# Feed-forward residual split into a scaling on ScalarE and an addition on VectorE or GpSimd, with a newly made instruction order

**Profile.** One profiled execution on the slowest core, in us unless ns is written; L12 is line 12 of the kernel. 1 busy time (PEld: TensorE's weight loads), 2 busy tenths in 40 slices (PEclk: granted clock), 3 DMA queues, 4 the chain that ended last, 5 costly groups with the idle time before them and its releaser, 6 DMA issues.

```text
span 175.2 us, 4316 instructions
## 1 busy us (share of the span) xinstructions
PE 162.6 (93%) x1454; PEld 123.0 (70%) x1454; DVE 141.9 (81%) x534; ACT 115.5 (66%) x220; POOL 92.5 (53%) x165
## 2 busy tenths in 40 slices
PE   6996789788999979999999999999999999999992
PEld 2592436575577857877588889678877886878891
DVE  0599999999899999974799993599848996868770
ACT  3766140165695559899979696667796588489181
POOL 2063186977622635780770298637944764852600
PEclk9999889999999999999999999999999999999998
DMA  5970000000000000000000000000000010110011
GB/s 147 343 313 7 0 0 4 0 0 0 6 2 0 2 4 0 6 0 0 4 0 0 4 0 4 2 0 4 0 2 4 0 32 4 60 34 0 11 55 60
DMA packets 5317, 4.86 MB, mean 28 GB/s; under 512 B 432, under 2 KB 4784, under 8 KB 5296
## 3 DMA queue, kind: packets, MB, share of 16 engines
q1 hardware_dynamic: 5152, 4.37, 7.6%
q10 hardware_dynamic: 144, 0.22, 0.3%
HBM read 3.54 MB, written 1.05 MB: 26 GB/s over the span
## 4 chain that ended last, share of the span: by engine, by line
PE 66%; DVE 19%; POOL 7%; issue 5%; ACT 2%; DVEq 0%; POOLq 0%
PE bank L765 9%; PE bank L738 9%; PE bank L718 9%; PE bank L703 4%; PE bank L784 4%; PE bank L750 4%; PE bank L637 4%; DVE stats L1151 3%; PE bank L684 3%; PE bank L756 3%; PE bank L646 3%; PE bank L807 2%; DVE x L1172 2%; PE bank L707 2%; PE bank L822 2%
## 5 line engine op out<-in xcount | busy, mean ns | idle before, releaser
L1270 DVE SCALAR_TENSOR_TENSOR work<-bank,picked 128x512 bf16<-128x512 f32 (+1 forms) x72 | 42.2, 621 | 3.3 <-PE bank L718 3.0
L930 ACT ACTIVATE work<-bank 128x1024 bf16<-128x1024 bf16 x32 | 32.5, 1030 | 11.2 <-PE bank L738 11.2
L1031 POOL TENSOR_TENSOR work<-grown,picked 128x512 bf16<-128x512 f32 x24 | 24.5, 1040 | 19.3 <-ACT grown L923 10.7
L738 PE MATMUL bank<-ident_b,work 128*128 128x128 bf16 x352 | 26.4, 219 | 1.0 <-DVE work L1270 1.0
L1003 POOL TENSOR_SCALAR rstd<-moments 128x4 f32<-128x4 f32 x24 | 7.0, 292 | 37.3 <-DVE moments L1156 36.9
L738 PEld LDWEIGHTS bank<-ident_b,work 128*128 128x128 bf16 x352 | 21.6, 98 | 6.6 <-DVE work L1270 2.4
L718 PE MATMUL bank<-up_w,xl 128*128 128x512 bf16 (+1 forms) x96 | 26.1, 362 | 0.0
L1151 DVE BATCH_NORM_STATS2 stats<-x 128x6 f32<-128x128 f32 x96 | 21.9, 279 | 4.7 <-DMA x<-in_u 4.6
L892 ACT ACTIVATE xn<-x,rstd 128x128 f32<-128x128 f32 x34 | 14.4, 488 | 16.0 <-POOL rstd L1012 16.0
L765 PE MATMUL bank<-down_w,work 128*128 128x128 bf16 x352 | 24.2, 219 | 0.5 <-ACT work L930 0.5
L765 PEld LDWEIGHTS bank<-down_w,work 128*128 128x128 bf16 x352 | 21.6, 98 | 3.3 <-ACT work L930 0.7
(11 more groups left out here) (125 smaller groups left out, 321.4 us busy)
## 6 DMA issues: line engine op xcount, KB each, us to landing
x<-in_u SPq DMA_DIRECT2D x4, 256.0 KB, 4.9
out<-x SPq DMA_DIRECT2D x8, 128.0 KB, 1.8
pack_up<-in_up SPq DMA_DIRECT2D x1, 704.0 KB, 7.8
pack_down<-in_down SPq DMA_DIRECT2D x1, 704.0 KB, 9.1
pack_ssm<-in_ssm SPq DMA_DIRECT2D x1, 320.0 KB, 6.2
pack_attention<-in_attention SPq DMA_DIRECT2D x1, 256.0 KB, 9.2
pack_moe<-in_moe SPq DMA_DIRECT2D x1, 229.0 KB, 7.8
pack_first<-in_first ACTq DMA_DIRECT2D x1, 216.0 KB, 3.5
```

The costliest lines, as they stand in the source:

```text
L738: last = nc.tensor.transpose(y[:, P * k:P * (k + 1)], hid[b][:, t, P * u:P * (u + 1)], ident_b[:])
L930: ins = nc.scalar.activation(hidT[b][:, g, 0:E, :], y.rearrange("p (u c) -> p u c", u=E), ACT.Square)
L1031: nc.gpsimd.tensor_tensor(h, g, weights, ALU.mult).then_inc(done["weigh_grown"][POOL][b], 1)
L1270: release(nc.vector.scalar_tensor_tensor(out=h, in0=u, scalar=0.0, in1=weights, op0=ALU.max, op1=ALU.mult), b, "up", n, t, j)
```

**Timings so far.**

- median of 3 executions: 178.68 us (176.96 to 178.68)
- the profiled execution: time, span: 177.01 us, 175.2 us
- busy PE, DVE, ACT, POOL: 162.6 (93%), 141.9 (81%), 115.5 (66%), 92.5 us (53%)
- mean granted clock of TensorE: 0.986 of full speed
- granted clock 16 to 22 us, 22 to 28 us: 0.85, 0.86
- granted clock 28 to 165 us: 1.00
- fillers (PE, L646 and L648): 9.7 us x30 and 2.8 us x6, the last at 31.8 us
- chain that ended last, by engine: PE 66%, DVE 19%, POOL 7%, issue 5%, ACT 2%

**Reference program.**

```python
x = L0_attn_u
x = x + 0.5 * _L0_ffn_ref(_layernorm(x), L0_ffn_weight)          # layer 0: x @ sign(W).T
x = x + _L0_attn_ref(_layernorm(x), ...)                         # layer 1: state-space scan
x = x + 0.5 * _L0_ffn_ref(_layernorm(x), L0_ffn_weight)          # layer 2: as layer 0
x = x + 0.5 * _L1_ffn_ref(_layernorm(x), ...)                    # layer 3: mixture, 2 of 8 experts, and a shared one
x = x + _L1_attn_ref(_layernorm(x), ...)                         # layer 4: linear attention, 16 heads
x = x + 0.5 * _L1_ffn_ref(_layernorm(x), ...)                    # layer 5: as layer 3
```

**Patch.** The step "residual" of layers 0 and 2 becomes two steps. "prescale" runs on ScalarE: it multiplies the four blocks of the product by rstd into a work tile and releases the bank. "join" adds that tile to x as one 128x512 operation on VectorE or on GpSimd, whichever `plan` picks. The statistics of the next layer wait for the join. In the scheduler's model, the steps of "table" now hold the port that VectorE and GpSimd share; the first fillers are seven instead of six and start at 1.4 us, and products before 6.6 us are reckoned at 0.43 us instead of 0.22 us; a run of one or no filler is not put in. LOOK (by how much a better ranked step may start later and still go first) falls from 0.01 to 0. The ranks STAGGER, BOOST and FINE are all new, as is RESERVE; of these four the numbers of the first and last are shown. The other steps' code and the matrix products other than fillers stay as they are.

```diff
-LOOK = 0.01
-STAGGER = [[-186.01, -389.65, -298.96, -94.68, 232.53, 37.6, -94.98],
-           [-37.85, -165.33, -74.88, 45.26, 120.12, -44.3, 150.08],
-           [-14.32, 384.41, -164.32, 31.63, 79.24, 21.8, -121.25],
-           [125.92, -35.04, 115.86, 76.95, -77.41, 52.32, -87.64]]
+LOOK = 0.0
+STAGGER = [[-55.27, -507.74, -339.86, -189.62, 307.63, -98.68, -65.59],
+           [-120.26, -68.77, -164.41, -126.18, 71.97, -214.12, -14.73],
+           [28.25, 485.84, -110.52, -8.25, 197.65, -220.97, -189.14],
+           [82.02, 38.0, -110.21, 116.45, -31.72, -245.57, -300.86]]
...
@@ -161,6 +162,7 @@
 WEIGH_GROWN = gp(1.27) | vec(0.68, True)
 WEIGH = (vec(0.68), vec(0.68), vec(0.55))
 SQUARES = (act(1.04), act(0.83))
+JOIN = vec(0.68, True) | gp(1.27)
 SSM_SUM = vec(0.68, True) | gp(1.27)
 SQUARE_F32 = gp(1.1) | vec(0.68, True) | act(0.63)
 HALF_EVACUATE = act(0.39) | vec(0.42)
@@ -169,9 +171,9 @@
 ROTATIONS = vec(0.68, True) | gp(1.2)
 
 RESERVE = {TENSOR: [0.0, 0.0, 0.0, 0.0, 0.0, 0.0, 0.0],
-           SCALAR: [-15.38, -86.71, -9.0, -76.05, 16.29, -6.92, 0.0],
-           VECTOR: [-14.28, 0.82, 20.0, 35.25, 125.32, -1.28, 0.7],
-           POOL: [-1.2, 0.34, -1.2, -36.4, 7.55, -8.4, -1.2],
+           SCALAR: [-17.26, -61.75, -43.34, -69.05, 21.88, -18.39, 0.0],
+           VECTOR: [-19.78, -3.12, 16.42, 15.88, 90.88, -18.18, 0.7],
+           POOL: [-14.82, -2.53, -18.31, -67.03, 22.71, -23.68, -1.2],
            SYNC: [0.0, 0.0, 0.0, 0.0, 0.0, 0.0, 0.0]}
 
 TOP2 = [vec(0.345)] + [vec(0.19) for _ in range(TOP2_STEPS - 1)]
@@ -187,7 +189,7 @@
 
     def layer_norm(n):
         for t in range(NT):
-            add("stats", (n, t), vec(0.28), [("residual_half", (n - 1, t // 2)) if n - 1 in MOE_LN else ("residual", n - 1)] if n else [])
+            add("stats", (n, t), vec(0.28), [("residual_half", (n - 1, t // 2)) if n - 1 in MOE_LN else ("join" if n - 1 in FFN_LN else "residual", n - 1)] if n else [])
         add("moments", n, {VECTOR: Cost(0.265, 0.35)}, [("stats", (n, t)) for t in range(NT)])
         if n in FFN_LN:
 
@@ -206,7 +208,8 @@
     def ffn(n):
         layer_norm(n)
         add("ffn", n, pe(0.89), [("evacuate", n)], fills=[("y", n)])
-        add("residual", n, {VECTOR: Cost(1.03, 1.12)}, [("ffn", n), ("root", n)], takes=[("y", n)])
+        add("prescale", n, act(1.3), [("ffn", n), ("root", n)], takes=[("y", n)])
+        add("join", n, JOIN, [("prescale", n)])
 
     def ssm(n):
         layer_norm(n)
@@ -305,8 +308,10 @@
     "table_first": (VECTOR, 4.9, [1.6]), "table": (VECTOR, 4.9, RUN_US), "up_weights": (SCALAR, 10.7, [1.45]),
     "shared_weights": (SCALAR, 11.7, [0.45]), "down_weights": (SCALAR, 13.5, [1.45])}
 
-WARM = [(1.3, 6)]
+WARM = [(1.4, 7)]
 PRODUCT_US = 0.22
+FIRST_PRODUCT_US = 0.43
+FIRST = 6.6
 SETUP_RANK = dict.fromkeys(("table_base", "table_bound", "table_root", "table_first", "table"), 150.0)
 X_LOADED = [4.4, 5.6, 6.6, 8.2]
 
@@ -336,13 +341,13 @@
     for name, (engine, start, each) in SETUP.items():
         for i, us in enumerate(each):
             me = (None, name, i)
-            todo[me] = ({engine: Cost(us, us + 0.08)}, [("signs",)] * (name == "sign_means"), [("signs",)] * (name == "signs"))
+            todo[me] = ({engine: Cost(us, us + 0.08, name == "table")}, [("signs",)] * (name == "sign_means"), [("signs",)] * (name == "signs"))
             before[me] = [(None, name, i - 1)] if i else []
             begin[me] = start
             rank[me] = SETUP_RANK.get(name, 1e3) + BOOST.get(name, 0.0) + FINE.get((name, min(i, 6)), LEVEL)[0]
     for i, (start, products) in enumerate(WARM):
         me = (None, "warm", (i, products))
-        todo[me], before[me], begin[me], rank[me] = ({TENSOR: Cost(products * PRODUCT_US)}, [("warm", i)], [("warm", i)]), [], start, -1e3
+        todo[me], before[me], begin[me], rank[me] = ({TENSOR: Cost(products * FIRST_PRODUCT_US)}, [("warm", i)], [("warm", i)]), [], start, -1e3
     before[None, "signs", 0].append((None, "sign_means", 0))
     for name, earlier in (("table_bound", "table_base"), ("table_root", "table_bound"), ("table_first", "table_root"), ("table", "table_first")):
         before[None, name, 0].append((None, earlier, 0))
@@ -397,12 +402,14 @@
 
             kept = sorted(range(BANKS), key=lambda j: bank_free[j])[:len(fills)]
             spare = [j for j in range(BANKS) if bank_free[j] <= engine_free[TENSOR] and j not in kept]
-            if spare:
-                j, products = spare[-1], int((at - engine_free[TENSOR]) * FILL / PRODUCT_US)
+            product = FIRST_PRODUCT_US if engine_free[TENSOR] < FIRST else PRODUCT_US
+            products = int((at - engine_free[TENSOR]) * FILL / product)
+            if spare and products > 1:
+                j = spare[-1]
                 order[TENSOR].append((None, "warm", (warmed, products)))
                 bank_of[None, ("warm", warmed)] = (j, turns[j])
                 turns[j] += 1
-                bank_free[j] = engine_free[TENSOR] + products * PRODUCT_US + 2.5 * HOP[TENSOR]
+                bank_free[j] = engine_free[TENSOR] + products * product + 2.5 * HOP[TENSOR]
                 warmed += 1
         engine_free[engine] = at + engines[engine].busy
         end[me] = at + engines[engine].done
@@ -443,7 +450,7 @@
     nth = {}
     for order in PLAN.values():
         for b, step, arg in order:
-            if step in ("normalise", "low", "weigh_grown", "shared_square", "ssm_back", "ssm_sum"):
+            if step in ("join", "normalise", "low", "weigh_grown", "shared_square", "ssm_back", "ssm_sum"):
                 engine = engine_of[b, step, arg]
                 nth[b, step, arg] = 1 + sum(k[:2] == (b, step) and engine_of[k] == engine for k in nth)
 
@@ -530,8 +537,8 @@
         gate_grown = sems("gate_grown")
         gate_ready = sems("gate_ready")
 
-        done = {step: {e: sems(f"{step}_{e}") for e in engines}
-                for step, engines in (("normalise", NORMALISE), ("low", LOW), ("weigh_grown", WEIGH_GROWN), ("shared_square", SQUARE_F32),
+        done = {step: {e: sems(f"{step}_{e}") for e in engines if e in {v for k, v in engine_of.items() if k[1] == step}}
+                for step, engines in (("join", JOIN), ("normalise", NORMALISE), ("low", LOW), ("weigh_grown", WEIGH_GROWN), ("shared_square", SQUARE_F32),
                                       ("ssm_back", SSM_SUM), ("ssm_sum", SSM_SUM))}
         query_below_done = sems("query_below_done")
         key_below_done = sems("key_below_done")
@@ -893,6 +900,15 @@
                                                 scale=rstd[b][:, 2, t:t + 1], bias=rstd[b][:, 3, t:t + 1])
                 last.then_inc(done["normalise"][SCALAR][b], 1)
 
+            def prescale(b, n):
+
+                y = read(act, b, "y", n)
+                act.wait_ge(rstd_done[b], n + 1)
+                for t in range(NT):
+                    cols = slice(P * t, P * (t + 1))
+                    last = nc.scalar.activation(tile[b][:, 8, cols], y[:, cols], ACT.Copy, scale=rstd[b][:, 2, t:t + 1])
+                release(last, b, "y", n)
+
             def evacuate(b, n):
                 y = read(act, b, "xT", n)
                 release(nc.scalar.activation(xT[b][:], y[:], ACT.Copy), b, "xT", n)
@@ -973,7 +989,7 @@
                 y = read(act, b, "oT", n)
                 release(nc.scalar.activation(tile[b][:, 5, :], y[:], ACT.Copy), b, "oT", n)
 
-            mine = {"normalise": normalise, "grow": grow, "evacuate": evacuate, "gate_exp": gate_exp, "shared_relu": shared_relu,
+            mine = {"prescale": prescale, "normalise": normalise, "grow": grow, "evacuate": evacuate, "gate_exp": gate_exp, "shared_relu": shared_relu,
                     "low": low, "query_below": query_below, "query_exp": query_exp,
                     "key_below": key_below, "key_exp": key_exp,
                     "o_evacuate": o_evacuate, "table_base": table_base, "up_weights": up_weights,
@@ -1030,6 +1046,11 @@
                 h, g, weights = weigh_views(b, arg)
                 nc.gpsimd.tensor_tensor(h, g, weights, ALU.mult).then_inc(done["weigh_grown"][POOL][b], 1)
 
+            def join(b, n):
+                taken(pool, b, "y", n)
+                flat = x[b][:].rearrange("p t d -> p (t d)")
+                nc.gpsimd.tensor_tensor(flat, flat, tile[b][:, 8, :], ALU.add).then_inc(done["join"][POOL][b], 1)
+
             def ssm_sum(b, n):
                 for i in range(2):
                     taken(pool, b, "bu", n, i)
@@ -1055,7 +1076,7 @@
                                                    rstd[b][:, 3, t:t + 1], ALU.mult, ALU.add)
                 last.then_inc(done["normalise"][POOL][b], 1)
 
-            mine = {"root": root, "normalise": normalise, "shared_square": shared_square, "low": low, "weigh_grown": weigh_grown, "table_root": table_root,
+            mine = {"root": root, "join": join, "normalise": normalise, "shared_square": shared_square, "low": low, "weigh_grown": weigh_grown, "table_root": table_root,
```

(87 more changed lines are left out.)

**Estimate beforehand.** It took VectorE as full from 10 to 50 us and TensorE from 80 to 165 us. A 2 us relief gave 176.7 us from 178.7, or 175.0 from 177.0; it took 175.8 us, range 172.0 to 179.5.

**After the run.** The edit cost 0.73% of the run time.

The kernel after takes 177.89 us (median of 12, 176.61 to 178.62) against 177.70 us for the kernel before (median of 12, 175.84 to 178.68). The ratio is 1.0073, 95% interval 1.0052 to 1.0094: slower by 0.7%. The medians lie closer than that because six of the twelve executions of the kernel before took 178.4 to 178.7 us, and the comparison leaves most of them out. The profiled execution after took 177.42 us, with a span of 175.6 us and a mean granted clock of 0.979.

The account below looks back on a forecast made before the run.

Parts of the forecast that it names:

- VectorE is the full engine from 10 to 50 us, and the split relieves it by at least 3.5 us: 10 to 50 us: VectorE busy 38.1 of 40 us; 8.9 us removed, at most 5.4 us of additions added.
- ScalarE takes 10 to 14 us of scalings and has the room: Feed-forward residuals: 32 scalings of 128x128 on ScalarE, 1.2 to 1.7 us for a batch and layer.
- The relief is worth 2 us: Before 80 us: VectorE's relief of 3.5 to 8.9 us counted as only 2 us off the time.
- The seventh first filler lies in time in which TensorE waits for inputs: 0: First fillers on TensorE: one more was claimed to change the time by 0.
- The way to the other side: Strongest case for slower: delays less 1 us of relief make 181.5 us; slower by over 1% had 0.22.
- longer chains: Residuals: 1.1 us becomes some 1.4 + 0.7, handover about 1.1 us more; 2 us lost in the slower case.
- holes behind 80 us: TensorE's full stretch from 80 us: the new order opens holes, 2 us lost in the slower case.

**Why the prediction was wrong.**

The prediction was 175.8 us, with faster by over 1% as the likeliest case. The kernel after took 177.89 us, inside the stated range of 172.0 to 179.5 us, but on the other side of the kernel before: 0.7% slower (1.0073, 1.0052 to 1.0094).

**The main cause of the outcome is TensorE's lower clock on the path that sets the time.** In the new order TensorE stands idle for 3.4 us before the first transposition of layer 1 at 17.9 us. Its granted clock then falls to the lower level, 1.2 GHz, from about 18 to 25 us, and the chain of waits in that stretch runs through TensorE: 6.3 us of its products from 19.6 to 26.0 us. With that hole filled by 14 more products that compute nothing, and nothing else changed, the granted clock stayed at 1.00 there and the kernel took 175.76 us, 2.1 us less, 0.9953 (0.9922 to 0.9985) of the kernel before. In the two traces the same steps of VectorE go from 0.53 us later to 2.33 us earlier between 21.6 and 26.7 us, so the gain arose there. The kernel before had a low stretch too, of 3.4 us, and lost nothing by it in its trace. With eight more filler products it ran at full clock in one execution, and VectorE's steps were 1.1 us earlier at 8.2 us, ahead of the low stretch, and still 1.1 us earlier at the end.

The Trainium skill says in "TensorE: Matmul & The Clock Gate", section "Part 1: The HAM clock gate", that a hardware block watches how busy TensorE has been and halves its clock, 2.4 to 1.2 GHz, after idle time. The traces of the kernel after agree with the two levels and the cause: the granted clock read 1.00 and 0.50, and it fell behind the hole of 3.4 us, and stayed at 1.00 there with the hole filled.

Point by point:

- **"VectorE is the full engine from 10 to 50 us, and the split relieves it by at least 3.5 us."** VectorE was the fullest engine there, 38.1 of 40 us busy. The chain of waits ran through it up to 28 us only; from 28 to 46 us it ran through GpSimd, TensorE and ScalarE, as the prediction also read, and there a relief of VectorE buys little. The operations alone fit too: 8.9 us of scaled additions left, and 2.8 us of joins came on VectorE, with four joins of 1.29 us on GpSimd. But the total of VectorE rose from 141.9 to 142.4 us. The planner filled the room with two more rotations of 128x512, a sum, two ReLUs and an evacuation, 4.9 us by their groups; the rest of the rise was not traced. 1.1 us of the 4.9 is one rotation that ran beside a join of GpSimd and took 1.73 instead of 0.67 us, so a join on GpSimd was not free for VectorE. From 10 to 50 us the relief was 2.8 us (38.1 to 35.3), below the 3.5 us called the least. With the old operation put back into the new order the kernel took 185.06 us, so nothing points to the split as the loss.

- **"ScalarE takes 10 to 14 us of scalings and has the room."** 32 scalings of 374 ns filled 9.2 us; ScalarE's total rose by 7.6 us to 123.1 us. It had the room; the cost was just under the range given.

- **"The relief is worth 2 us."** This is the step that failed. It took a relieved VectorE for a shorter path and set no price on what the path would pass through next, which was TensorE, at the lower clock. The order itself has a gain: with the clock full in both, by closed holes, the new order took 175.76 us and the old one 176.64 us, 0.9 us apart, and 0.6% by their ratios to the kernel before (0.9953 and 1.0011, with intervals that overlap slightly at 0.998). That is the direction forecast, under half of the 2 us, and not quite clear of the spread; how much of it is VectorE's relief is not known, as the whole order changed. The lower clock cost the new order 2.1 us, so the gain turned into a loss.

- **The granted clock was in the profile and not in the sum.** Before, the windows of 16 to 22 us and 22 to 28 us stood at 0.85 and 0.86. A dip can be free or dear. The kernel before with six filler products fewer had a hole of 3.3 us and a low stretch of some 6.8 us, like the kernel after, and took 176.96 us, 1.0008 (0.9974 to 1.0041) of the kernel before, while its chain of waits passed through VectorE. The kernel before with eight more filler products instead had its dip behind another hole, where the chain passed through TensorE from 25.7 to 29.0 us, and took 177.10 us against 175.89 us at full clock, one execution each; 1.36 us of delay arose at the dip.

- **"The seventh first filler lies in time in which TensorE waits for inputs: 0."** Read wrongly. The kernel before has 13 products in three runs there, which end at 6.9 us, and the kernel after only 7, which end by 4.7 us; the first transposition starts at 4.7 instead of 6.8 us. In the kernel before, the chain of waits runs through these fillers from 1.4 to 6.9 us, so they set the time there, and the retimed fillers took 2 us off it. Those 2 us were lost again by 17.9 us, where the first transposition of layer 1 starts in both (17.85 and 17.94 us), behind GpSimd's roots and ScalarE's normalised blocks. TensorE's last fillers ahead of it end at 14.6 instead of 16.0 us, so its hole is longer: 3.4 instead of 1.8 us.

- **The way to the other side** was named as longer chains and holes behind 80 us, with 181.5 us (its terms, set on 178.7 us, add up to 181.7 us). Holes behind 80 us were small: 84.93 of 85 us busy became 84.15 of 85. The longer chains of the split were not the cause either. With the hole filled, a scaling and a join of VectorE stand on the chain with 1.15 and 0.70 us, against 1.13 us for the old operation, 0.7 us more and not 1.1 us. Without the split the new order took 185.06 us, and with the split and full clock 175.76 us.

Left open: with eight more fillers the kernel before took 178.40 us as a median, 1.3 us more than the trace that holds the dip, and where those are lost is not known. Each table of ranks was changed together with the cost model; which entry made the longer hole was not tried.

**What to carry to other kernels.**

Before pricing a relief, follow the chain of waits and ask which engine it passes to once the full one is relieved, and at what clock that engine will then run. A hole of TensorE before a stretch that hangs on TensorE can cost time by the clock behind it (2.1 us here). Where the rest waited for another engine, a low stretch of the same length was free in its trace. Products that compute nothing are not free either where the first useful one waits behind them. Where a planner may choose the engines, look for the freed time in the engine's total after the change: here it was given away to other steps at once.

**What the runs showed of the hardware that was not expected.**

- Filler products ahead of a stretch changed the time by 2.1 us (177.89 to 175.76 us) without touching a useful instruction, and the same kind of edit changed nothing in another order of the same work (176.64 us with both holes closed against 176.57 us for the kernel before on the same chip).
- Closing one hole made the kernel before slower (1.0090, 1.0049 to 1.0131, 178.40 us as a median). In the traces the dip moved from about 20 us, where TensorE had slack, to about 25 us, where the chain passed through it; that accounts for 1.2 us, and the rest is open.
- Behind one and the same hole of 1.8 us in one and the same kernel, the clock fell in one traced execution (177.10 us) and stayed full in the other (175.89 us).
- The first fillers run at the lower clock, 0.43 us each, and speed up to 0.22 us at a time that differs by execution. In five traces of the kernel before and its variants the 13 of them ended between 5.8 and 6.9 us, and VectorE's steps at 8.2 us shifted with them, by up to 1.1 us.
- A rotation of 128x512 on VectorE that started 0.08 us after a join on GpSimd took 1.73 us, in the kernel after and with its hole filled alike; the other five took 0.66 to 0.70 us. Nothing else was varied to test the cause.
- In the low stretches the same group of eight products (the 128x128 ones of the scan's input from xT) took 2.04 us instead of 1.13 us, and a 128x128 transposition group 0.92 instead of 0.63 us where the dip began inside it.
